# Adaptive-norm block with attention and routed experts: stack loads, peak products, idle products and weight loads reordered in the first stage

## The chip, the cores and the metric

The kernel runs on one core of one Trainium2 chip. The metric is the device time of one execution in microseconds, over all inputs as given; lower is better. Times are the median of three runs.

## The reference, cut to what matters

```python
x = L0_attn_x                                    # 2 x 1024 x 512, float32
mod = (silu(c) @ wmod).reshape(2, 6, 1, -1)
sa, ca, ga, sb, cb, gb = (mod[:, i] for i in range(6))
ga = (2 * (ga >= 0) - 1) * maximum(abs(ga), 0.25)          # gb likewise
h = layernorm(x) * (1 + ca) + sa
x = x + ga * attention(h)
h = layernorm(x) * (1 + cb) + sb
x = x + gb * routed_experts(h)
# attention(h): q = h @ Wq.T (4 query groups x 8 heads x 16), k, v = h @ Wk.T, h @ Wv.T (8 heads x 16)
#   a_dot = softmax(q k / 4) v
#   a_mem = sigma(q) @ memory / (sigma(q) @ memory_norm),  sigma = elu
#   out = a_dot * (1 - w) + a_mem * w,  w = sigmoid(memory_weight)
# routed_experts(h): top 2 of 8 experts, silu(h @ w0) * (h @ w1) @ wo, weighted and summed
```

## The kernel before

There are three programs one after the other: `project_and_attend`, `route` and `experts`. The change is in the first, and the order of its work is written out by hand, as one list of calls for each engine, tied by semaphores. Each engine and each DMA queue takes its own list in order. All plain loads and stores of this program are issued by SyncE (`sp`), on one queue.

**The first stage** turns the 16 tiles of 128 tokens into q, k, v and the memory part. It goes by quarters j = 0 to 3 of 512 tokens and in each by units n = 0 to 5: four blocks of 128 columns of q, one of k, one of v. `project(j, n)` (TensorE, line 937) is four steps of three matmuls (high and low parts of float32 values, as fp32r) into one of two PSUM banks. Then ScalarE takes `keep_q` (exponential and positive part, lines 578 and 579), `keep_high` (line 570) and `turned_slice` (line 563), and VectorE takes `keep_low` (line 769), `cut_exp` (line 776), `take_memory` and `low_slice` (line 752). `store_parts(j, n)` (SyncE, lines 298 and 300) writes the high and low parts of q and k to DRAM; the two buffers of each part alternate, so `keep_high` and `keep_low` of a unit wait for the store of the unit before the last. `turn_slice` (line 918) transposes the normalised rows of the next quarter, and `turn_v` (line 946) the values of the quarter before.

The memory part of a tile i: `remember(i)` on TensorE (line 954, four float32 products of 129 columns), `take_memory(i)` on VectorE (a reciprocal, line 784, and four products with the gate, line 787), and `add_memory(i)` on GpSimd (line 424), after `add_sigma` (line 420), which makes the left operand for `remember` of the next quarter. One memory tile is taken at each of the units 0 to 3 of quarters 1 to 3, the last four at the end of the stage. The gates are found by VectorE in quarter 0, stored to DRAM and spread over the partitions by SyncE (`spread_gates`, lines 350 and 353); `take_memory(0)` waits for the spread.

**Peaks.** The attention of a group (one batch and one head; 16 groups) subtracts the maximum of each score row. A first product makes the scores only to find that maximum: `score_peak(p)` (TensorE, line 968, two matmuls) into a PSUM slot and `find_peak(p)` (VectorE, line 798, a reduction over 1024 columns). A peak waits until its slot is free; the first 18 share one slot, later ones alternate between two. Both need the stacks of the group, which `load_stacks(g)` reads back from DRAM: for each of two halves a row of ones (first three groups only), and for each of three parts one DMA for k (32 KB) and one for q (256 KB), lines 308 to 316. Peaks 0 to 14 stand in the first stage: peak 0 behind projection (2,4), peaks 1 and 2 behind (2,5), and two behind each projection of quarter 3 (the first right behind the projection, the second behind `remember`). `load_stacks(0)` stands in SyncE's list after the stores of quarter 1. Peaks 15 to 23 stand in the tail, between the last `remember`s and the first scores.

When 16 peaks of a group are there, `turn_shift(g, c)` (line 977) transposes them, ScalarE and GpSimd cut them into a high and a low part (`keep_shift`, `rest_of_shift`), and `load_shift(g, c)` (SyncE, line 328) copies them into the stack.

**Attention** goes by s = 0 to 127 (eight steps k a group) and four heads h in each: `score(s, h)` (line 1044), a peak of the next group, and four products of `weigh` (line 1060) for the step before. For s = 0 there is nothing to weigh. Turned peaks, outputs and the rows of the second modulation go through the same three PSUM banks as the scores, in an order that `ring_of_scores` lists. The weights of the second modulation (`wmod_b`, three DMAs of 1 MB, line 385) are loaded by SyncE in group 0, ahead of `clear_slots` (line 358, 768 KB) and `load_shift(1, 0)`; `modulate_rows` (line 1081) uses them at group 1, step 3, and `find_gates_b` runs on GpSimd in group 2.

Of the kernel before, what the change touches and what calls it, by code (L numbers as in the profile page):

```python
# [128 lines left out]
def ring_of_scores():  # L129
# [9 lines left out]
    for s in range(GROUPS * STEPS):  # L139
        g, k = s // STEPS, s % STEPS  # L140
        for h in range(NQ):
            add("score", s, h, 0)
            add("score", s, h, 1)
            if h == 1:
                if k == 2:
                    add("shift", g, 1)
                if k == 6 and g + 1 < GROUPS:
                    add("shift", g + 1, 0)
                if (g, k) == (1, 3):
                    add("rows")  # L150
# [9 lines left out]
def lead_peaks(j, n):  # L160

    if j == 2 and n >= 4:
        return [0] if n == 4 else [1, 2]
    if j == 3:
        return [3 + 2 * n, 4 + 2 * n]
    return []


def project_and_attend(nc, core, m, dram):
# [50 lines left out]
    ps_out = core.psum[:, 3, :]  # L220
    slots = [core.psum[:, 4 + 2 * u:6 + 2 * u, :] for u in range(2)]
# [23 lines left out]
    part_stored = [core.sem(f"part_stored{u}") for u in range(2)]  # L245
    dve_own = core.sem("dve_own_a")
# [26 lines left out]
    with nc.Block() as block:  # L273
        @block.sync
        def _(sp):
# [25 lines left out]

            def load_stacks(g):

                b, h, u = g // NH, g % NH, g % BUFFERS
                for half, row in enumerate(HALVES):
                    keys = slice(b * SEQ + half * CHUNK, b * SEQ + (half + 1) * CHUNK)
                    if g < BUFFERS:
                        sp.dma_start(stack_k[u][row + PARTS_ROWS:row + SHIFTED_ROWS, :].bitcast(F32)
                                     .rearrange("p (a n) -> p a n", n=P),
                                     m.ones[0:2, None, :].to_broadcast([2, 4, P])).then_inc(stack_loaded[u], 16)  # L310
                    for part, (q_from, k_from) in enumerate(((HIGH, HIGH), (HIGH, LOW), (LOW, HIGH))):
                        rows = slice(row + part * DH, row + (part + 1) * DH)
                        of = slice(h * DH, (h + 1) * DH)
                        sp.dma_start(stack_k[u][rows, :].bitcast(F32),
                                     dram.k_parts[k_from, of, keys]).then_inc(stack_loaded[u], 16)
                        sp.dma_start(stack_q[u][rows, :, :, :].bitcast(F32),
                                     dram.q_parts[q_from, of, 2 * b:2 * b + 2]).then_inc(stack_loaded[u], 16)
# [59 lines left out]
            for g in range(GROUPS):  # L377
# [17 lines left out]
                if g == 1:  # L395
# [6 lines left out]
                if g == 3:  # L402
# [11 lines left out]
        def _(pool):  # L414
# [7 lines left out]
            def add_memory(i):  # L422
                pool.wait_ge(mem_used, i + 1)
                nc.gpsimd.tensor_tensor(m.x[:, i, :], m.x[:, i, :], mem_out[i % 2], ALU.add).then_inc(mem_added, 1)

            for j in range(QUARTERS):
                for n in range(NQ):
                    add_sigma(j, n)
                    if j:
                        add_memory(PER * (j - 1) + n)  # L430
            for i in range(TILES - PER, TILES):
                add_memory(i)

# [15 lines left out]

            def rest_of_shift(g, c):  # L450

                n = 2 * g + c
                pool.wait_ge(unit_free, place["shift", g, c] + 1)
                wait(pool, shift_loaded, 64 * (n - 1))
# [1384 lines left out]
```

## Time and profile before

| | us |
|---|---|
| median of three runs | 1715.34 (1707.16 to 1720.23) |
| the profiled execution | 1713.66 |
| its span | 1711.8 |
| TensorE busy in it | 1555.8 (91%) |
| VectorE, ScalarE, GpSimd busy | 902.5, 815.2, 560.1 |

All times of a trace are microseconds from the start of the span of one profiled execution. PE is TensorE's matmuls, PEld its weight loads, DVE VectorE, ACT ScalarE, POOL GpSimd, SPq SyncE's queue of DMA issues. "L798" is line 798 of the kernel. PEclk is the clock that TensorE was granted, where 1.00 is 2.4 GHz and 0.50 is 1.2 GHz. A row of a timeline gives the start, the busy time, engine, line and operation, what is written and read, the shape and the number of instructions, and in brackets how long the engine stood idle ahead of it and what ended that. Busy times of matmuls overlap, so the distance between two starts is what an instruction costs. A float32 matmul is recorded as two instructions.

### The profile page before, as it was taken

The page shows a single profiled execution, that of the slowest core. Times are in us where ns is not written, and L with a number is a line of the kernel's source. Part 1 is how long each engine was busy: PE and PEld are TensorE (multiplying, and loading weights), DVE is VectorE, ACT ScalarE, POOL GpSimd, SP SyncE. Part 2 cuts the span into 40 slices and gives each one's busy share as a digit, 9 for nine tenths or more (in the row PEclk, how much of TensorE's full clock was granted, in tenths as well). Part 3 has the DMA queues.
Part 4 walks back from the last instruction along what each step waited for, and adds up shares of the span by engine and source line. Part 5 has one row for each costly group of instructions (what it writes and reads, how often), then busy time and mean ns, then how long its engine had stood idle before and what let it go on. Part 6 is the DMA issues. An engine that isn't in the chain of part 4 may idle for free. (4 is left out here: it accounts for less than half of the span.)

```text
span 1711.8 us, 28433 instructions
## 1 busy us (share of the span) xinstructions
PE 1555.8 (91%) x10412; PEld 960.8 (56%) x10413; DVE 902.5 (53%) x1079; ACT 815.2 (48%) x1531; POOL 560.1 (33%) x371
## 2 busy tenths in 40 slices
PE   6888989999999999999965099999999999999994
PEld 2665333333333333333334078888888888888883
DVE  4557869999999999999654011121211111212115
ACT  3531668888888888888852011221212112211120
POOL 0223011512222222111101580447280808072855
PEclk8998789999999999999987599999999999999997
DMA  6354364445444444452263541405231404052436
GB/s 229 111 128 104 55 146 96 75 96 103 99 99 100 99 100 100 99 135 102 77 245 136 191 154 31 172 30 178 85 124 44 158 31 178 25 179 66 129 106 121
DMA packets 75086, 194.08 MB, mean 113 GB/s; under 512 B 10808, under 2 KB 13160, under 8 KB 73204
## 3 DMA queue, kind: packets, MB, share of 16 engines
q1 hardware_dynamic: 56340, 151.42, 33.1%
q0 software_dynamic: 7424, 20.98, 4.5%
q10 hardware_dynamic: 11232, 20.45, 3.6%
q8 instruction: 60, 0.98, 0.3%
q14 instruction: 30, 0.25, 0.1%
HBM read 123.29 MB, written 68.44 MB: 112 GB/s over the span
## 5 line engine op out<-in xcount | busy, mean ns | idle before, releaser
L798 DVE TENSOR_REDUCE arena<-psum 128x1 f32<-128x1024 f32 x512 | 624.7, 1222 | 75.6 <-PE psum L968 70.8
L671 ACT ACTIVATE arena<-psum 128x512 f32<-128x512 f32 x1024 | 555.6, 597 | 102.0 <-PE psum L1044 84.1
L1582 PE MATMUL psum<-w_parts,xT_parts 128*128 x1872 | 449.7, 396 | 2.9 <-DVE xT_parts L1706 1.7
L1582 PEld LDWEIGHTS psum<-w_parts,xT_parts 128*128 128x128 f32 x1872 | 348.1, 189 | 74.2 <-issue 3.5
L1060 PE MATMUL psum<-arena 128*32 128x256 f32 x4096 | 331.1, 395 | 8.8 <-ACT arena L642 8.2
L1044 PE MATMUL psum<-stack_q,stack_k 50*128 50x512 f32 x1024 | 271.2, 505 | 5.7 <-DMA stack_q<-shift_low 5.4
L1044 PEld LDWEIGHTS psum<-stack_q,stack_k 50*128 50x128 f32 x1024 | 106.0, 186 | 221.4 <-ACT arena L671 195.2
L968 PE MATMUL psum<-stack_k,stack_q 48*128 48x512 f32 x1024 | 220.4, 411 | 7.6 <-DVE arena L798 6.8
L1718 DVE TENSOR_TENSOR hidden<-hidden,psum 128x512 f32<-128x512 f32 x78 | 53.7, 688 | 295.7 <-PE psum L1582 295.7
L1712 DVE TENSOR_TENSOR hiddenT_parts<-psum,hiddenT_parts 128x512 fp32r<-128x512 f32 x78 | 53.9, 692 | 258.0 <-ACT hiddenT_parts L1663 258.0
L1060 PEld LDWEIGHTS psum<-arena 128*32 128x32 f32 x4096 | 82.5, 108 | 184.6 <-issue 125.1
L1433 POOL TENSOR_TENSOR w_parts<-w_raw,w_parts 128x4096 fp32r<-128x4096 f32 (+1 forms) x21 | 158.6, 7554 | 3.0
L455 POOL TENSOR_TENSOR shift_low<-arena,shift_high 16x128 fp32r<-16x128 f32 x32 | 14.2, 443 | 338.0 <-ACT arena L633 337.8
L1503 POOL CAST rest_parts<-rest_raw 128x2048 fp32r<-128x2048 f32 x8 | 15.2, 1894 | 333.4 <-DMA rest_raw<-in_wo 333.4
L1605 PE MATMUL psum<-w_parts,hiddenT_parts 128*128 x468 | 117.2, 399 | 7.3 <-issue 5.5
L1669 ACT COPY y_rows<-psum 128x512 f32<-128x512 f32 x39 | 22.9, 586 | 205.0 <-PE psum L1605 205.0
L1657 ACT ACTIVATE hidden<-psum 128x512 f32<-128x512 f32 x78 | 46.7, 599 | 140.3 <-PE psum L1582 140.3
L968 PEld LDWEIGHTS psum<-stack_k,stack_q 48*128 48x128 f32 x1024 | 103.7, 192 | 16.3 <-DVE arena L798 13.0
L1605 PE MATMUL psum<-rest_parts,hiddenT_parts 128*128 128x512 f32 x468 | 112.5, 390 | 0.0
L1663 ACT CAST hiddenT_parts<-psum 128x512 fp32r<-128x512 f32 x78 | 45.7, 587 | 126.7 <-PE psum L1592 97.8
L1605 PEld LDWEIGHTS psum<-w_parts,hiddenT_parts 128*128 128x128 f32 x468 | 85.3, 188 | 25.7 <-issue 9.2
L1649 ACT CAST xT_parts<-psum 128x512 fp32r<-128x512 f32 x39 | 22.9, 587 | 159.9 <-PE psum L1564 159.9
(177 smaller groups left out, 1302.5 us busy)
## 6 DMA issues: line engine op xcount, KB each, us to landing
w_raw<-in_w SPq DMA_DIRECT2D x14, 2048.0 KB, 10.0
stack_q<-q_parts SPq DMA_DIRECT2D x96, 256.0 KB
w_parts<-first_parts SPq DMA_DIRECT2D x2, 5120.0 KB, 22.3
slots_x<-arena SPq DMA_DIRECT2D x13, 768.0 KB, 3.8
slots_y<-arena SPq DMA_DIRECT2D x13, 768.0 KB, 8.3
x_rows<-slots_x ACTq DMA_DIRECT2D x39, 256.0 KB, 2.7
slots_y<-y_rows ACTq DMA_DIRECT2D x39, 256.0 KB, 2.0
rest_raw<-in_wo SPq DMA_DIRECT2D x8, 1024.0 KB, 6.0
```

What stands on the lines that cost most here:

```text
L671: nc.scalar.activation(probs[s % 2][:, half, h, :], unit_bank(unit), ACT.Exp, scale=DH ** -0.5).then_inc(unit_free, 1)
L798: nc.vector.tensor_reduce(peaks[:, g % 2, column:column + 1], slots[slot_of(p)].rearrange("p b n -> p (b n)"), AX, ALU.max, negate=True).t ...
L968: last = nc.tensor.matmul(slots[slot_of(p)][:, half, :], stack_q[g % BUFFERS][rows, c, head, s:s + P], stack_k[g % BUFFERS][rows, :], star ...
L1044: nc.tensor.matmul(unit_bank(unit + half), stack_k[u][rows, t * P:(t + 1) * P], stack_q[u][rows, c, h, :], start=True, stop=True).then_inc ...
L1060: last = nc.tensor.matmul(ps_out[32 * head:32 * head + 32, columns], values[g % 2][:, 4 * half + t, :], probs[s % 2][:, half, head, column ...
L1433: nc.gpsimd.tensor_tensor(low, raw, high, ALU.subtract)
L1582: last = nc.tensor.matmul(ps, xT[:, u, x_part, k, :], parts[:, buffer, at:at + CHUNK], start=k + p == 0, stop=k == KD - 1 and p == 2)
L1605: last = nc.tensor.matmul(ps_y, hiddenT_parts[c][:, h_part, k, :], w, start=c + k + p == 0, stop=c == 1 and k == 3 and p == 2)
L1657: nc.scalar.activation(hidden[:, c], ps_gate[c], ACT.Silu).then_inc(silu_ready, 1)
L1663: nc.scalar.copy(hiddenT_parts[c][:, HIGH], ps_hT[c].rearrange("p (k s) -> p k s", k=4)).then_inc(hT_ready, 1)
L1712: nc.vector.tensor_tensor(hiddenT_parts[c][:, LOW], ps_hT[c].rearrange("p (k s) -> p k s", k=4), hiddenT_parts[c][:, HIGH], ALU.subtract). ...
L1718: nc.vector.tensor_tensor(hidden[:, c], hidden[:, c], ps_up[c], ALU.mult).then_inc(hidden_ready, 1)
```

## The change

What it does, by engine:

- **SyncE**: the six pairs of `load_stacks(0)` are issued in twos behind the stores of (2,0), (2,1) and (2,2), after a wait for the store of (2,0); the load of the second modulation's weights moves from the middle of group 0 to its end, behind `load_shift(1, 0)`; the steps that use the rows move from group 1 to 2, the store of the gate from 3 to 4.
- **TensorE**: no peaks in quarter 2; in quarter 3 units 0 to 2 take two peaks, one after the projection's second step and one at the end of the unit, units 3 to 5 three, after the first and the third step and at the end. In the tail there is an idle product of 384 columns into an unused bank (`stay_busy`) behind most steps, and one more behind each peak of s = 0. `turn_v(3)` stands earlier, `modulate_rows` in group 2.
- **VectorE**: only the reciprocal is left of `take_memory` (`invert_memory`); all but the last peak of a unit are reduced ahead of `keep_low`, the last at the unit's end.
- **ScalarE**: the new `take_memory` scales the four products by the reciprocals, and waits for the gates' store, not for their spread. `keep_shift(0, 0)` stands between the last tiles.
- **GpSimd**: `add_memory` first multiplies by the gate, then adds; `rest_of_shift(0, 0)` stands behind tile 13; `find_gates_b` in group 3.

```diff
 def lead_peaks(j, n):
 
-    if j == 2 and n >= 4:
-        return [0] if n == 4 else [1, 2]
     if j == 3:
-        return [3 + 2 * n, 4 + 2 * n]
+        return [2 * n, 2 * n + 1] if n < 3 else [3 * n - 3, 3 * n - 2, 3 * n - 1]
     return []
...
+    ps_idle = core.psum[:, 0, 0:3 * P]
...
             for j in range(QUARTERS):
                 for n in range(V_BLOCK):
                     store_parts(j, n)
+                    if j == 2 and n < 3:
+                        if n == 0:
+                            for u in range(2):
+                                sp.wait_ge(part_stored[u], 32 * (5 + (u == 0)))
+                        for half, part in ((2 * n) // 3, (2 * n) % 3), ((2 * n + 1) // 3, (2 * n + 1) % 3):
+                            load_stack_part(0, half, part)
                 if j == 0:
                     spread_gates()
-                if j == 1:
-                    for u in range(2):
-                        sp.wait_ge(part_stored[u], 2 * 16 * 5)
-                    load_stacks(0)
...
                 if g == 0:
                     load_stacks(2)
-                    for t in range(3):
-                        sp.dma_start(wmod_b[:, t], wm[3 + t]).then_inc(wmod_b_loaded, 16)
...
                 if g + 1 < GROUPS:
                     load_shift(g + 1, 0)
+                if g == 0:
+                    for t in range(3):
+                        sp.dma_start(wmod_b[:, t], wm[3 + t]).then_inc(wmod_b_loaded, 16)
...
             def add_memory(i):
+                if i == 0:
+                    pool.wait_ge(gates_spread, 32)
                 pool.wait_ge(mem_used, i + 1)
+                nc.gpsimd.tensor_tensor(mem_out[i % 2], mem_out[i % 2], gate_mem[:, i // TPB, :], ALU.mult)
+                pool.drain()
                 nc.gpsimd.tensor_tensor(m.x[:, i, :], m.x[:, i, :], mem_out[i % 2], ALU.add).then_inc(mem_added, 1)
...
+            def take_memory(i):
+
+                if i == 0:
+                    act.wait_ge(gates_stored, 32)
+                act.wait_ge(den_ready, i + 1)
+                wait(act, mem_added, i - 1)
+                for g in range(NQ):
+                    last = nc.scalar.activation(mem_out[i % 2][:, g * KV:(g + 1) * KV], ps_mem[:, g, 0:KV], ACT.Copy,
+                                                scale=m.mem_den[:, g:g + 1])
+                last.then_inc(mem_used, 1)
...
+            def invert_memory(i):
 
                 dve.wait_ge(mem_psum, i + 1)
-                wait(dve, mem_added, i - 1)
-                if i == 0:
-                    dve.wait_ge(gates_spread, 32)
-                own.done(nc.vector.reciprocal(m.mem_den[:, :], ps_mem[:, :, KV]))
-                own.sync()
-                for g in range(NQ):
-                    last = nc.vector.scalar_tensor_tensor(
-                        mem_out[i % 2][:, g * KV:(g + 1) * KV], ps_mem[:, g, 0:KV], m.mem_den[:, g:g + 1],
-                        gate_mem[:, i // TPB, g * KV:(g + 1) * KV], ALU.mult, ALU.mult)
-                last.then_inc(mem_used, 1)
+                wait(dve, mem_used, i)
+                nc.vector.reciprocal(m.mem_den[:, :], ps_mem[:, :, KV]).then_inc(den_ready, 1)
...
                     led = lead_peaks(j, n)
-                    if led:
-                        find_peak(led[0])
+                    for p in led[:-1]:
+                        find_peak(p)
                     if n < V_BLOCK:
                         keep_low(j, n)
...
-                    for p in led[1:]:
+                    for p in led[-1:]:
                         find_peak(p)
...
-            def project(j, n):
+            def project(j, n, led):
...
+                    if len(led) == 2 and k == 1:
+                        score_peak(led[0])
+                    if len(led) == 3 and k in (0, 2):
+                        score_peak(led[k // 2])
                 last.then_inc(block_psum, 1)
...
+            def stay_busy():
+
+                nc.tensor.matmul(ps_idle, m.ident, m.consts[:, 0:3 * P], start=True, stop=True)
+
+            pe.wait_ge(low_ready, TILES)
             remember(TILES - 4)
+            stay_busy()
             score_peak(IN_FIRST_STAGE)
+            stay_busy()
+            turn_v(QUARTERS - 1)
             remember(TILES - 3)
+            stay_busy()
...
             for p in range(IN_FIRST_STAGE + 3, LEAD):
                 score_peak(p)
+                stay_busy()
...
                     if s:
                         weigh(s - 1, h // 2, h % 2)
+                    else:
+                        nc.tensor.matmul(ps_out[:, 0:3 * P], m.ident, m.consts[:, 0:3 * P], start=True, stop=True)
```

## Rows read from the trace of the kernel before

**Rows 1.** Stretch, busy PE, PEld, DVE, ACT, POOL, then PEclk, DMA share, GB/s.
```profile
155.00:191.00 36.00, 31.21 (x135) 16.82 (x137) 27.25 (x39) 10.48 (x21) 6.87 (x11) 0.53 0.39 51
```
**Rows 2.** Waits from 54 to 90 us: total, times, longest.
```profile
DVE mem_den L784 <- DMA gate_att<-gates_a: 5.4, 1, 5.4
```
**Rows 3.** Timeline of TensorE, quarter 1.
```profile
67.05 0.66 PE L918 MATMUL psum<-consts,mod 128*128 128x128 f32 x4 [2.42 <-DVE mod L743]
67.54 1.77 PE L954 MATMUL psum<-arena 128*128 128x129 f32 x8
...
74.89 1.13 PE L954 MATMUL psum<-arena 128*128 128x129 f32 x8 [1.48 <-DVE arena L787]
...
87.92 0.63 PE L946 MATMUL psum<-consts,arena 128*128 128x128 f32 x4 [0.87 <-DVE hT_parts L752]
```
**Rows 4.** Timeline of TensorE, quarter 2 and the start of quarter 3.
```profile
98.42 1.13 PE L954 MATMUL psum<-arena 128*128 128x129 f32 x8
99.31 0.48 PE L937 MATMUL psum<-hT_parts,wqkv_high 128*128 128x512 f32 x1
...
112.18 2.06 PE L954 MATMUL psum<-arena 128*128 128x129 f32 x8 [5.32 <-POOL arena L420]
...
123.17 0.50 PE L968 MATMUL psum<-stack_k,stack_q 48*128 48x512 f32 x2 [1.32 <-DVE arena L798]
123.60 0.50 PE L937 MATMUL psum<-hT_parts,wqkv_high 128*128 128x512 f32 x1
```
**Rows 5.** Timelines of SyncE's queue and ScalarE; DMA issues by line.
```profile
90.75 0.85 SPq L308 DMA_DIRECT2D stack_k<-consts  x1
...
97.95 0.42 SPq L298 DMA_DIRECT2D q_parts<-part_high  x1
...
108.97 0.69 ACT L570 ACTIVATE part_high<-psum,arena 128x512 fp32r<-128x512 f32 x1 [5.36 <-DMA q_parts<-part_low]
...
q_parts<-part_low SPq DMA_DIRECT2D x12, 256.0 KB, 2.0
```
**Rows 6.** One microsecond in which only stores were on the queue.
```profile
107.00:108.00 1.00, 0.00 (x0) 0.00 (x0) 0.00 (x0) 0.00 (x0) 0.00 (x0) 1.00 1.04 381
```
**Rows 7.** Timelines of TensorE and VectorE, units (3,0) and (3,1).
```profile
126.55 0.50 PE L968 MATMUL psum<-stack_k,stack_q 48*128 48x512 f32 x2
...
128.53 0.75 DVE L769 SCALAR_TENSOR_TENSOR part_low<-psum,arena,part_high 128x512 fp32r<-128x512 f32 x1 [0.21 <-ACT part_high L570]
...
129.53 0.18 DVE L784 RECIPROCAL mem_den<-psum 128x4 f32<-128x4 f32 x1
...
130.79 1.21 DVE L798 TENSOR_REDUCE arena<-psum 128x1 f32<-128x1024 f32 x1
...
132.06 0.50 PE L968 MATMUL psum<-stack_k,stack_q 48*128 48x512 f32 x2 [0.20 <-DVE arena L798]
```
**Rows 8.** Timeline of TensorE, the tail and the first scores.
```profile
155.46 1.20 PE L954 MATMUL psum<-arena 128*128 128x129 f32 x8
...
175.20 0.80 PE L1044 MATMUL psum<-stack_q,stack_k 50*128 50x512 f32 x2
...
190.68 0.50 PE L1044 MATMUL psum<-stack_q,stack_k 50*128 50x512 f32 x2
...
193.58 0.50 PE L1044 MATMUL psum<-stack_q,stack_k 50*128 50x512 f32 x2
...
194.23 0.64 PE L1060 MATMUL psum<-arena 128*32 128x256 f32 x8
194.80 0.50 PE L1044 MATMUL psum<-stack_q,stack_k 50*128 50x512 f32 x2
```
**Rows 9.** Timelines of SyncE's queue and TensorE, groups 0 and 1.
```profile
204.58 8.45 SPq L358 DMA_DIRECT2D slots_x<-arena  x1
...
226.37 0.79 PE L1044 MATMUL psum<-stack_q,stack_k 50*128 50x512 f32 x2 [5.37 <-DMA stack_q<-shift_low]
...
235.01 0.50 PE L1044 MATMUL psum<-stack_q,stack_k 50*128 50x512 f32 x2
```

More of the change, by code:

```diff
@@ new lines, in load_stack_part @@
+            def load_stack_part(g, half, part):
+                b, h, u = g // NH, g % NH, g % BUFFERS
+                row = HALVES[half]
+                keys = slice(b * SEQ + half * CHUNK, b * SEQ + (half + 1) * CHUNK)
+                if g < BUFFERS and part == 0:
+                    sp.dma_start(stack_k[u][row + PARTS_ROWS:row + SHIFTED_ROWS, :].bitcast(F32)
+                                 .rearrange("p (a n) -> p a n", n=P),
+                                 m.ones[0:2, None, :].to_broadcast([2, 4, P])).then_inc(stack_loaded[u], 16)
+                q_from, k_from = ((HIGH, HIGH), (HIGH, LOW), (LOW, HIGH))[part]
+                rows = slice(row + part * DH, row + (part + 1) * DH)
+                of = slice(h * DH, (h + 1) * DH)
+                sp.dma_start(stack_k[u][rows, :].bitcast(F32),
+                             dram.k_parts[k_from, of, keys]).then_inc(stack_loaded[u], 16)
+                sp.dma_start(stack_q[u][rows, :, :, :].bitcast(F32),
+                             dram.q_parts[q_from, of, 2 * b:2 * b + 2]).then_inc(stack_loaded[u], 16)
@@ L319, in load_shift @@
+            def load_stacks(g):
+                for half in range(2):
+                    for part in range(3):
+                        load_stack_part(g, half, part)
             def load_shift(g, c):
@@ L430, in _, with rest_of_shift @@
                         add_memory(PER * (j - 1) + n)
+            def rest_of_shift(g, c):
+                n = 2 * g + c
+                pool.wait_ge(unit_free, place["shift", g, c] + 1)
+                wait(pool, shift_loaded, 64 * (n - 1))
+                nc.gpsimd.tensor_tensor(shift_low[0:16, n % 2, :], shift_raw[n % 2][0:16], shift_high[0:16, n % 2, :],
+                                        ALU.subtract).then_inc(shift_low_ready, 1)
             for i in range(TILES - PER, TILES):
                 add_memory(i)
+                if i == TILES - 3:
+                    rest_of_shift(0, 0)
             pool.wait_ge(mem_psum, TILES)
@@ L590, in keep_v, with keep_shift @@
                 nc.scalar.copy(v[:, PER * j:PER * (j + 1), :], ps_hT[1].rearrange("p (t n) -> p t n", t=PER)).then_inc(v_kept, 1)
+            def take_memory(i):
[7 more added lines that the diff above has]
+                last.then_inc(mem_used, 1)
+            def keep_shift(g, c):
+                n, unit = 2 * g + c, place["shift", g, c]
+                act.wait_ge(unit_full, unit + 1)
+                wait(act, shift_loaded, 64 * (n - 1))
+                wait(act, shift_low_ready, n - 1)
+                nc.scalar.copy(shift_high[0:16, n % 2, :], unit_bank(unit)[0:16, 0:P])
+                nc.scalar.copy(shift_raw[n % 2][0:16], unit_bank(unit)[0:16, 0:P]).then_inc(unit_free, 1)
             keep_row(SCALE_A)
@@ L623, in _ @@
                         keep_v(j - 1)
+            take_memory(TILES - 4)
             keep_v(QUARTERS - 1)
-            def keep_shift(g, c):
-                n, unit = 2 * g + c, place["shift", g, c]
-                act.wait_ge(unit_full, unit + 1)
-                wait(act, shift_loaded, 64 * (n - 1))
-                wait(act, shift_low_ready, n - 1)
-                nc.scalar.copy(shift_high[0:16, n % 2, :], unit_bank(unit)[0:16, 0:P])
-                nc.scalar.copy(shift_raw[n % 2][0:16], unit_bank(unit)[0:16, 0:P]).then_inc(unit_free, 1)
+            take_memory(TILES - 3)
+            keep_shift(0, 0)
+            take_memory(TILES - 2)
+            take_memory(TILES - 1)
             def keep_output(g, c):
@@ L1032, in _ @@
                 score_peak(p)
+                stay_busy()
             def score(s, h):
```

61 lines of the change are left out of this document (20 added, 41 removed).

## The prediction, made before the changed kernel was run

> **What bounds the kernel now.** I read the busy time by stages first. The change touches the first stage (up to 175 us on the span's clock) and the first two groups of attention. One stretch shows what is wrong there: from 155 to 191 us the granted clock was 0.53 though TensorE was busy 31.2 of 36 us [rows 1]. So TensorE is what everything waits for, and part of the time it runs at the lower of its two levels (1.2 instead of 2.4 GHz). Then I read the waits and TensorE's timeline for its pauses.
>
> - VectorE waits 5.4 us for the spread of the gates in `take_memory(0)` [rows 2]; TensorE feels 1.48 us of it in `remember(1)`, and 0.87 us more at `turn_v(0)`, where the low part of a slice is late behind the same engine [rows 3].
> - At 112.18 TensorE resumes after a pause of 5.32 us [rows 4]. `load_stacks(0)` is issued from 90.75 on, and the store of (2,0) only at 97.95, behind its 14 DMAs; ScalarE's `keep_high(2,2)` needs that store landed and starts at 108.97, 5.36 us late [rows 5].
> - At 226.37 the first score of group 1 starts after 5.37 us, waiting for the shift rows; SyncE had queued the 3 MB of modulation weights and a slot clearing ahead, and the issue of that clearing alone took 8.45 us [rows 9].
>
> **The change part by part.** "Quarter 2 (n)" is projection unit (2,n). Zero is the trace's clock.
>
> 1. *Gates.* VectorE no longer waits for the spread; ScalarE waits only for the 4 KB stores ahead of the spread, and GpSimd takes the gate product. The pauses of 1.48 and 0.87 us go [rows 3]: **-2.35**. What hides the rest: ScalarE gets four 128-column activations per tile, a new operation. Bounds: 0.69 us each, which is a 512-column activation [rows 5], to a quarter of that, 0.17, by columns; I take 0.2, so 0.8 us a unit. Its chain per unit is then 1.98 us to the high part, 1.22 us in VectorE [rows 7] and 0.8, together 4.0 against a TensorE period of some 4.1, so it hides; at 0.69 each it would add up to 1.9 us a unit for eight units, which is the far bound. GpSimd goes from 2.6 to 3.9 us a unit, also under 4.1.
>
> 2. *Stack loads between the stores.* The pause of 5.32 us goes. After it the clock was low: `remember` took 2.06 us at 112.18 where the one at 98.42 took 1.13 [rows 4], and the projection behind it lost, I estimate, two thirds of that again: 1.55 together. **-6.9.** What is late next: SyncE waits for store (2,0) (issued about 96.7, landed 98.8), then two parts, a store pair, two parts, a store pair, two parts. The price of a part: from first issue 90.75 to 108.97 is 18.2 us; less the 2.0 us that a lone store takes and 1.4 for the store pair (256 KB at 381 GB/s is 0.7 us) leaves 14.8 for six parts, 2.4 each [rows 5, 6]. Transfers: 100.6 to 105.3, store (2,1) to 106.7, parts to 111.4, store (2,2) to 112.8, parts to 117.4. `keep_high(2,3)` needs (2,1) at 107.5: free. `keep_high(2,4)` needs (2,2) at 110.5 and gets it near 113: 2.4 us, of which projection (3,0) feels **+0.75**, since (2,5) and `turn_v` lie between. Peak 0 now stands after the second step of (3,0), at 116.0, and the last stack part lands near 117.6: **+1.6** (0 to 3).
>
> 3. *Peaks out of quarter 2.* three `score_peak` of 0.43 us (123.17 to 123.60), and a pause of 1.32 between the last two [rows 4]: **-2.6**.
>
> 4. *Quarter 3.* Peaks 0 to 14 all use one PSUM slot, so each waits until VectorE has reduced the one before. TensorE's own work per unit falls, but look at the order on VectorE: reduce A (inside the projection), `keep_low`, `cut_exp`, reciprocal, and only then reduce B (the unit's last peak). Let P be the end of a projection. `keep_low` starts at P+1.98 (126.55 to 128.53), the reciprocal is over at P+3.2 (129.75), a reduction takes 1.21 and TensorE goes on 0.06 later (130.79 to 132.06) [rows 7]. So B's slot is free at P+4.44. TensorE wants it for the next A at P+2.8 (`remember` 0.89, B 0.43, two steps 1.45): it stands 1.7 us in the middle of a projection. The unit becomes 4.44 + peak 0.43 + two steps 1.49 = 6.36. Before, it was 5.37 to 5.5, for two peaks each.
>  From n=3 there are three peaks a unit and A stands after one step: wanted at P+2.1, free at P+4.44, a pause of 2.36, then A 0.43, two steps 1.49, B 0.43, one step 0.80: 7.59. Unit 4 has no `cut_exp`: its last peak is free at P+2.78, then 3.15 to P5, and 1.03 to the end of peak 14. Sum from the start of (3,0): 1.49 + 1.92 + 2 x 6.36 + 2 x 7.59 + 2.78 + 3.15 + 1.03 = 38.3, against 31.86 (123.60 to 155.46 [rows 4, 8]): **+6.4**.
>  Clock: after a pause of 2.42 us TensorE was at the lower level (`remember` 1.77), after 1.48 us it was not (1.13) [rows 3]. I take a fall at the two pauses of 2.36 and none at those of 1.7; each costs a little over what it cost in part 2, 1.75 us: **+3.5** (0 to 7).
>  The Trainium skill (TensorE: Matmul & The Clock Gate, "A second HAM failure mode: psum-queue depth-cycling") tells of a kernel whose brief pauses between groups of matmuls made the clock swing between its levels. By it the pauses of 1.7 us would each cost a fall as well. The trace shows full speed after 1.48 us, so the sum doesn't use it.
>
> 5. *Tail and idle products.* An idle product is 384 columns; `remember` takes 0.89 us for 4 x 129 columns [rows 4], so 0.66 us, and 1.3 at the lower level. From the end of peak 14: four `remember` 3.4, eight idle products 5.3, three peaks 1.3, `turn_v` and `turn_shift` 0.6: 10.6; ScalarE's last `take_memory` ends near 10.9. GpSimd's products (2.7 us a tile) are ahead of that, as it needs only tile 13 added (7.8). Then six peaks paced by VectorE's 1.14 us: the first score starts at 17.2, against 19.74 (155.46 to 175.20 [rows 8]): **-2.6**. The shift rows, behind `load_stacks(1)`, land near 15: covered by 2 us.
>  Then 175.20 to 190.68, 15.5 us, was nine heads, most at 2.16 (8.64 us for four from 226.37 on [rows 9]); at full clock a head is 1.22 (193.58 to 194.80), of which score and peak take 0.65 (to 194.23) [rows 8]. With an idle product in each of the first four (0.65 + 0.66 = 1.31) it is 5.3 + 6.1 = 11.4. **-4.1.** That needs the full clock to be held; the six peaks with their idle products fill 1.0 of each 1.14 us.
>
> 6. *Weights a group later.* `load_shift(1,0)` goes ahead of the 3 MB: the 5.37 us go, and four heads at the lower level (226.37 to 235.01, 8.64 us) become 4.9 [rows 9, 8]: **-9.1**. What is late next: 3.1 MB at 381 GB/s are 8.2 us [rows 6], then `load_stacks(3)`, some 13, then the shift rows of (1,1), which land about 2 us ahead of their score. `modulate_rows`, its copies and `find_gates_b` move by a group unchanged: nothing.
>
> **Sum:** -2.35 - 6.9 + 0.75 + 1.6 - 2.6 + 6.4 + 3.5 - 2.6 - 4.1 - 9.1 = -15.4. The profiled execution took 1713.66 (span 1711.8), so 1698.3. The median is 1.7 above it: **1700**, 0.9% under before. About 1% (17 us) is what a measurement of this kernel can tell from no change; its three runs span 13 us.
>
> **Rivals.**
> - *No fall of the clock in quarter 3* (R1): 3.5 us less, 1696.5. For: projections are dense work. Against: 2.42 us was enough once.
> - *All four mid-projection pauses drop the clock* (R2): 3.5 more, 1703.5. For: each peak beside the pause is thin work. The skill's page above is this case.
> - *The slot is not what paces quarter 3* (R3): if B were reduced as soon as its product is there, a unit would be 4.6 to 5.4 us and quarter 3 some 30 instead of 38.3, without falls: 12 us less, 1688. Against: the order of calls on VectorE.
> - *A transfer takes the place of the ones removed* (R4): if the parts between the stores move as slowly as 3 us each, or the shift rows of (1,1) come behind the weights, 3 to 8 us come back: 1706. The cover is only 2 us.
> - *The low clock stays* (R5, slower than before). Place: from the first 1.7 us pause to the first scores. At the lower level everything of TensorE doubles and the idle products with it: quarter 3 goes to about 57 (+15 over my sum), the tail from 17.2 to 33 (eight idle products 10.6 and six peaks at 2.0), and the heads lose their 4: about 1735. It decides once the low stretches give back 15.4 us, which is about half of quarter 3 and tail together. For: the stretch before stayed low for over 30 us though TensorE was busy 87% of it [rows 1]. Against: dense work brought it back within 4 us in both cases of rows 3 and 4.
>
> **How the numbers follow.** Forecast 0.42, R1 0.22, R2 0.11, R3 0.09, R4 0.08, R5 0.08. Faster by over 1% means under 1698.2: a third of the forecast's own spread (1695 to 1705), most of R1, all of R3: 0.41. Slower by over 1%: R5, 0.07. Within 1%: 0.52. The range takes R1, R2, R4 and most of the bounds in and leaves out R5 and the better half of R3: 1689 to 1711.
>
> **What would show it.** `take_memory(0)`'s wait gone and TensorE without pause from 74 to 110; L570 at (2,4) waiting about 2 us for a store; in quarter 3 pauses of 1.7 and then 2.4 us ahead of `score_peak`, released by the reduction, and the sixth unit ending 38 to 43 us after the first began; clock near 1.0 from the tail on; no pause at the first score of group 1. Wrong would be: peaks in quarter 3 that start without a pause (then it is faster), or a clock near 0.5 in the tail (then it is slower), or a pause at the second half of group 1.

## The result, and the profile after

| | before | after |
|---|---|---|
| median | 1715.34 | **1699.58** (1696.38 to 1701.92) |
| ratio, 95% interval | | 0.9915 [0.9886, 0.9944] |
| profiled execution, its span | 1713.66, 1711.8 | 1699.58, 1697.8 |

The kernel is 0.85% faster: predicted 1700 (1689 to 1711). The sum agrees with the total better than its terms do, so the terms come first.

To compare terms, both traces are cut at five points of the same work: U, the first transposes of quarter 1's slice (67.05 [rows 3], now 65.24); the start of projection (3,0) (123.60 [rows 4], now 113.17); T, the tail's first `remember` (155.46 [rows 8], now 154.62); the first score (175.20, now 174.47); the tenth head (190.68, now 186.72); and E, the last products of `weigh` (866.13, now 853.54).

| Stretch | before | after | difference | predicted |
|---|---|---|---|---|
| U to projection (3,0) | 56.55 | 47.93 | -8.6 | -11.1 |
| (3,0) to T | 31.86 | 41.45 | +9.6 | +11.5 |
| T to first score | 19.74 | 19.85 | +0.1 | -2.6 |
| first score to tenth head | 15.48 | 12.25 | -3.2 | -4.1 |
| tenth head to E | 675.45 | 666.82 | -8.6 | -9.1 |
| U to E | 799.08 | 788.30 | **-10.8** | **-15.4** |

The remaining 3.2 us of the 14.0 between the spans lie ahead of U (1.8) and behind E (1.4), where the code is the same. So by these two profiles the change is worth about 11 us, not 15 (the interval of the ratio, 10 to 20 us, holds both), and part of the agreement in the total is luck.

The granted clock in quarter 3, in the tail and in the first scores; in the last two stretches together it was 0.53 before [rows 1] (columns as there):

```profile
113.00:155.00 42.00, 32.48 (x141) 20.99 (x142) 22.30 (x28) 13.97 (x32) 15.28 (x12) 0.96 0.25 88
155.00:175.00 20.00, 19.20 (x87) 10.06 (x85) 12.62 (x14) 5.42 (x19) 11.94 (x15) 1.00 0.73 92
175.00:191.00 16.00, 16.00 (x121) 6.13 (x121) 14.06 (x12) 13.06 (x26) 0.68 (x2) 1.00 0.01 2
```

TensorE runs at full clock through tail and first scores. It now stands idle in quarter 3: 32.48 us busy of 42.

TensorE's timeline, from quarter 1 to the first peak (answers to [rows 3, 4]):

```profile
65.73 1.77 PE L980 MATMUL psum<-arena 128*128 128x129 f32 x8
...
71.44 1.06 PE L980 MATMUL psum<-arena 128*128 128x129 f32 x8
...
76.16 1.13 PE L980 MATMUL psum<-arena 128*128 128x129 f32 x8 [0.47 <-POOL arena L429]
...
94.82 1.13 PE L980 MATMUL psum<-arena 128*128 128x129 f32 x8
...
99.15 1.13 PE L980 MATMUL psum<-arena 128*128 128x129 f32 x8
...
103.48 1.13 PE L980 MATMUL psum<-arena 128*128 128x129 f32 x8
...
108.12 0.63 PE L972 MATMUL psum<-consts,arena 128*128 128x128 f32 x4 [0.73 <-issue]
...
113.17 0.47 PE L959 MATMUL psum<-hT_parts,wqkv_high 128*128 128x512 f32 x1 [1.68 <-DVE part_low L799]
...
116.15 0.50 PE L994 MATMUL psum<-stack_k,stack_q 48*128 48x512 f32 x2 [1.37 <-DMA stack_q<-q_parts]
```

The pauses of 1.48, 0.87 and 5.32 us are gone. In their place: a unit takes 4.33 us (94.82, 99.15, 103.48) where it took 4.11, and three pauses stand at the seam to quarter 3 (the 0.73 at 108.12 ends when VectorE's late `low_slice` is over, at 108.02). One of 0.47 us is new at `remember(2)`: its row names GpSimd, but ScalarE's `take_memory(1)` was over only at 76.02, and in reduce_first the same pause is put down to ScalarE. ScalarE and VectorE beside these units (answers to [rows 5, 7]), first ScalarE, then VectorE, then GpSimd:

```profile
94.55 0.70 ACT L591 ACTIVATE arena<-psum,arena 128x512 f32<-128x512 f32 x1
...
97.86 1.14 ACT L612 ACTIVATE arena<-psum,mem_den 128x128 f32<-128x128 f32 x4 [0.88 <-DVE mem_den L812]
98.88 0.70 ACT L591 ACTIVATE arena<-psum,arena 128x512 f32<-128x512 f32 x1
...
105.48 0.69 ACT L583 ACTIVATE part_high<-psum,arena 128x512 fp32r<-128x512 f32 x1 [0.98 <-DMA q_parts<-part_low]
...
111.45 0.69 ACT L583 ACTIVATE part_high<-psum,arena 128x512 fp32r<-128x512 f32 x1 [2.89 <-DMA q_parts<-part_low]
```
```profile
96.44 0.75 DVE L799 SCALAR_TENSOR_TENSOR part_low<-psum,arena,part_high 128x512 fp32r<-128x512 f32 x1 [2.30 <-ACT part_high L583]
97.11 0.63 DVE L806 TENSOR_SCALAR arena<-arena 128x512 f32<-128x512 f32 x1
```
```profile
96.16 1.29 POOL L437 TENSOR_TENSOR x_tokens<-x_tokens,arena 128x512 f32<-128x512 f32 x1
```

ScalarE is the pacer: from `keep_q` to `keep_low` 1.89 us (94.55 to 96.44), from there to the new `take_memory` 1.42 (to 97.86), and `take_memory` 1.02 (to 98.88), together 4.33. `cut_exp` (line 806) takes 0.63 us while GpSimd adds beside it.

TensorE's timeline in quarter 3, and VectorE's in its second unit:

```profile
122.49 0.50 PE L994 MATMUL psum<-stack_k,stack_q 48*128 48x512 f32 x2 [1.35 <-DVE arena L820]
...
128.85 0.51 PE L994 MATMUL psum<-stack_k,stack_q 48*128 48x512 f32 x2 [1.33 <-DVE arena L820]
...
135.19 0.50 PE L994 MATMUL psum<-stack_k,stack_q 48*128 48x512 f32 x2 [2.04 <-DVE arena L820]
...
142.87 0.49 PE L994 MATMUL psum<-stack_k,stack_q 48*128 48x512 f32 x2 [2.04 <-DVE arena L820]
...
145.28 0.80 PE L994 MATMUL psum<-stack_k,stack_q 48*128 48x512 f32 x2
...
148.16 0.50 PE L994 MATMUL psum<-stack_k,stack_q 48*128 48x512 f32 x2
```
```profile
126.51 0.75 DVE L799 SCALAR_TENSOR_TENSOR part_low<-psum,arena,part_high 128x512 fp32r<-128x512 f32 x1 [2.25 <-ACT part_high L583]
...
127.60 1.19 DVE L820 TENSOR_REDUCE arena<-psum 128x1 f32<-128x1024 f32 x1
```

The peak whose reduction starts at 127.60 was made at 125.42. VectorE stood idle for 2.25 us ahead of `keep_low`, with that reduction next but three in its list. From one such pause to the next it is 6.36 and 6.34 us, then 7.68, and 7.47 from 142.87 to the next (150.34). The clock falls once, behind the second pause of 2.04 (peaks 0.80 at 145.28, 0.50 again at 148.16).

The tail, the first scores and group 1 on TensorE (answers to [rows 8, 9]), then SyncE's queue, first in quarter 2 (answer to [rows 5]), then in group 0 (answer to [rows 9]):

```profile
154.62 1.16 PE L980 MATMUL psum<-arena 128*128 128x129 f32 x8
155.62 0.81 PE L1043 MATMUL psum<-consts 128*128 128x384 f32 x2
156.36 0.51 PE L994 MATMUL psum<-stack_k,stack_q 48*128 48x512 f32 x2
...
166.86 0.50 PE L994 MATMUL psum<-stack_k,stack_q 48*128 48x512 f32 x2 [0.80 <-ACT arena L612]
167.30 0.91 PE L1043 MATMUL psum<-consts 128*128 128x384 f32 x2
168.14 0.49 PE L994 MATMUL psum<-stack_k,stack_q 48*128 48x512 f32 x2
...
174.47 0.49 PE L1081 MATMUL psum<-stack_q,stack_k 50*128 50x512 f32 x2
...
186.72 0.50 PE L1081 MATMUL psum<-stack_q,stack_k 50*128 50x512 f32 x2
...
217.00 0.50 PE L1081 MATMUL psum<-stack_q,stack_k 50*128 50x512 f32 x2
...
221.94 0.50 PE L1081 MATMUL psum<-stack_q,stack_k 50*128 50x512 f32 x2
```
```profile
95.13 0.85 SPq L308 DMA_DIRECT2D stack_k<-consts  x1
...
211.10 0.59 SPq L334 DMA_DIRECT2D stack_q<-shift_low  x1
211.73 2.79 SPq L415 DMA_DIRECT2D arena<-in_wmod  x3
```

An idle product costs 0.74 us (155.62 to 156.36), and 0.84 behind a peak (167.30 to 168.14), so the last six peaks stand 1.27 us apart and are no longer paced by VectorE's 1.14. Group 1's first score (217.00) starts without a pause, and its first four heads take 4.94 us.

### The profile page after: what moved, and what is told of

The parts are those of the page before. It is cut to its first block and busy times, and to the rows that moved or that the text cites. A ratio compares the mean times of both kernels' runs of the same rounds, so it can differ in the third digit from the quotient of the medians.

```text
span 1697.8 us, 28551 instructions
## 1 busy us (share of the span) xinstructions
PE 1551.3 (91%) x10448; PEld 954.9 (56%) x10449; DVE 887.5 (52%) x1015; ACT 832.8 (49%) x1595; POOL 580.8 (34%) x387
## 5 line engine op out<-in xcount | busy, mean ns | idle before, releaser
L1097 PE MATMUL psum<-arena 128*32 128x256 f32 x4096 | 327.2, 391 | 9.0 <-ACT arena L673 8.5
L1081 PE MATMUL psum<-stack_q,stack_k 50*128 50x512 f32 x1024 | 266.0, 498 | 0.3 <-ACT arena L687 0.2
L994 PE MATMUL psum<-stack_k,stack_q 48*128 48x512 f32 x1024 | 214.4, 401 | 10.2 <-DVE arena L820 8.0
```

Of the source, the lines that this page charges most:

```text
L994: last = nc.tensor.matmul(slots[slot_of(p)][:, half, :], stack_q[g % BUFFERS][rows, c, head, s:s + P], stack_k[g % BUFFERS][rows, :], star ...
L1081: nc.tensor.matmul(unit_bank(unit + half), stack_k[u][rows, t * P:(t + 1) * P], stack_q[u][rows, c, h, :], start=True, stop=True).then_inc ...
L1097: last = nc.tensor.matmul(ps_out[32 * head:32 * head + 32, columns], values[g % 2][:, 4 * half + t, :], probs[s % 2][:, half, head, column ...
```

## The experiments

Differences by profile are of U to E, against 788.30 in the changed kernel; those by median are against its 1699.58. The experiments ran later than the changed kernel, in two sets on two chips, each set beside new runs of the kernel before (medians 1712.44 and 1712.53), and each ratio is to those; the changed kernel's own is 0.9915 [0.9886, 0.9944]. The intervals of loads_back and no_idle overlap it, so that these two edits are worth some 4 us rests on the rows of single profiles. staggered, memory_back and no_gate_product are the second set.

**reduce_first**: the last peak of a unit is reduced ahead of `keep_low` too.

```diff
-                    for p in led[:-1]:
+                    for p in led:
                         find_peak(p)
...
-                    for p in led[-1:]:
-                        find_peak(p)
```

> The changed kernel with one edit: VectorE reduces every peak of a unit of quarter 3 ahead of keep_low, the unit's last one too. Theory: quarter 3 is paced by the peak slot, because the last peak of a unit is reduced only behind keep_low, cut_exp and the reciprocal; each of units 1 and 2 loses 1.4 us and each of units 3 and 4 2.0 us in the middle of a projection. With the edit the last peak is free about 2.7 us after the projection's end instead of 4.4, the pauses of 1.35 and 2.04 us shrink below 0.5, and the time from the first peak of (3,0) to the first remember of the tail goes from 38.5 us to about 31; the whole is 6 to 8 us under the changed kernel, some 1692. Rival: quarter 3 is paced by TensorE and ScalarE together and the slot only shows where the time is spent; then keep_low starts later, the pause moves to the next projection's wait for part_low, and the total stays within 2 us of the changed kernel.

1689.91 (1685.96 to 1692.15), 0.9873 [0.9852, 0.9894]; 9.7 us under the changed kernel by median, 10.7 by profile.

```profile
116.17 1.13 PE L978 MATMUL psum<-arena 128*128 128x129 f32 x8
117.23 0.50 PE L992 MATMUL psum<-stack_k,stack_q 48*128 48x512 f32 x2
...
121.40 1.13 PE L978 MATMUL psum<-arena 128*128 128x129 f32 x8
...
124.28 0.50 PE L992 MATMUL psum<-stack_k,stack_q 48*128 48x512 f32 x2 [0.42 <-DVE arena L820]
```
```profile
117.77 1.22 DVE L820 TENSOR_REDUCE arena<-psum 128x1 f32<-128x1024 f32 x1 [1.81 <-PE psum L992]
118.91 0.74 DVE L799 SCALAR_TENSOR_TENSOR part_low<-psum,arena,part_high 128x512 fp32r<-128x512 f32 x1
```

The peak of 117.23 is reduced from 117.77 on, ahead of `keep_low`, and its slot is free when TensorE comes. A unit takes 5.23 us (116.17 to 121.40), first peak to T 31.5 us instead of 38.5, and the clock is 1.00 from 111 to 200 us. From (3,0) to T it is 33.4 us, against 31.9 before and 41.5 in the changed kernel: the place of one call on VectorE is most of what quarter 3 cost, 8.0 us. The other 3.2 of the 10.7 lie between U and (3,0), where the code is that of the changed kernel, and are not the edit's (see "Open" below).

**staggered**: reduce_first, and the stack parts spread: two behind the store of (1,4), one behind each of (2,0) to (2,3).

```diff
-                    if j == 2 and n < 3:
-                        if n == 0:
-                            for u in range(2):
-                                sp.wait_ge(part_stored[u], 32 * (5 + (u == 0)))
-                        for half, part in ((2 * n) // 3, (2 * n) % 3), ((2 * n + 1) // 3, (2 * n + 1) % 3):
-                            load_stack_part(0, half, part)
+                    if (j, n) == (1, V_BLOCK - 1):
+                        for u in range(2):
+                            sp.wait_ge(part_stored[u], 32 * 5)
+                        load_stack_part(0, 0, 0)
+                        load_stack_part(0, 0, 1)
+                    if j == 2 and n < 4:
+                        load_stack_part(0, (n + 2) // 3, (n + 2) % 3)
```

> The changed kernel with two edits: every peak of a unit of quarter 3 is reduced ahead of keep_low, and the stack parts are issued two behind the store of (1,4), after a wait for the stores of quarters 0 and 1, and one behind each of the stores of (2,0) to (2,3), instead of in twos behind (2,0) to (2,2). Theory: the last part then lands near 110 on the trace's clock, so that the waits for a store at keep_high(2,3) and keep_high(2,4) (0.98 and 2.89 us on ScalarE, 1.68 us on TensorE ahead of projection (3,0)) and the wait for the stack at the first peak (1.37 us) both go: 2 to 3 us under the kernel with the first edit alone, some 13 us and more than 1% under the changed kernel's time less 4, near 1687. Rival: TensorE stays paced by ScalarE's units of 4.33 us in quarter 2 and the stores behind the first two parts come late instead: within 1 us of the kernel with the first edit alone, 1690.

1685.63 (1683.21 to 1688.72), 0.9826 [0.9785, 0.9867]: the fastest version, 14 us under the changed kernel. TensorE's waits from 65 to 140 us (total, times, longest):

```profile
PE psum L939 <- DVE mod L774: 2.4, 1, 2.4
PE psum L993 <- DVE arena L821: 1.3, 3, 0.4
```

Nothing waits for a stack or a store any more. But reduce_first's own profile had only 1.01 and 0.28 us of such pauses, and U to E differs by 0.6 us (776.97 against 777.56), while the medians differ by 4.3 across two chips and their intervals touch. The first `remember` was at the lower clock in staggered (1.81 us) and at full clock in reduce_first (1.06). From the second on, staggered is 1.5 us shorter to (3,0) (38.6 against 40.2) and 0.4 from there to T, near the 2 to 3 that were expected. That the two beat the changed kernel is shown; what the spreading adds rests on this pair of profiles.

**loads_back**: `load_stacks(0)` whole behind quarter 1 again, the rest as changed.

```diff
                 if j == 0:
                     spread_gates()
+                if j == 1:
+                    for u in range(2):
+                        sp.wait_ge(part_stored[u], 2 * 16 * 5)
+                    load_stacks(0)
```

> The changed kernel with load_stacks(0) issued in one piece after the stores of quarter 1, as before. Theory: keep_high(2,2) waits about 5 us for a store behind 14 DMAs and TensorE pauses about 5 us with 1.5 us at the lower clock behind it, while the two pauses that the new order brought (1.68 us ahead of projection (3,0), 1.37 us at its first peak) go: 3 to 4 us above the changed kernel. Rival: the new waits and the pause are worth the same and the difference is under 1.5 us.

1703.72 (1703.23 to 1705.07), 0.9949 [0.9929, 0.9968]: 4.1 more by median, 3.7 by profile.

```profile
110.34 2.06 PE L978 MATMUL psum<-arena 128*128 128x129 f32 x8 [6.46 <-POOL arena L427]
```

The stall (6.46 us where some 5 were expected) and the low clock behind it are back, and the pauses ahead of (3,0) and the first peak are gone. So part 2 was worth 4 us net, where its terms were -6.9 + 0.75 + 1.6 = -4.55.

**weights_back**: the second modulation's weights ahead of `load_shift(1, 0)` again.

```diff
                     load_stacks(2)
+                    for t in range(3):
+                        sp.dma_start(wmod_b[:, t], wm[3 + t]).then_inc(wmod_b_loaded, 16)
...
-                if g == 0:
-                    for t in range(3):
-                        sp.dma_start(wmod_b[:, t], wm[3 + t]).then_inc(wmod_b_loaded, 16)
```

> The changed kernel with the three weight loads of 1 MB issued where they were before, ahead of the slot clearing and of load_shift(1,0). Theory: the pause of some 5.4 us at the first score of group 1 returns and the first four heads after it run at the lower clock (3.7 us): about 9 us above the changed kernel. Rival: the pause came from the slots' order on the queue and not from these 3 MB, or the load costs its time elsewhere in the new place: then the difference is under 4 us.

1708.85 (1701.14 to 1714.66), 0.998 [0.9958, 1.0002]: 9.3 more by median, and first score to E 10.3 more (689.39 against 679.07).

```profile
217.09 0.80 PE L1080 MATMUL psum<-stack_q,stack_k 50*128 50x512 f32 x2 [5.07 <-DMA stack_q<-shift_low]
```

The pause and the low clock behind it (a score 0.80 us) are back. This edit is most of what the change gains.

**no_idle**: without the idle products.

```diff
             def stay_busy():
 
-                nc.tensor.matmul(ps_idle, m.ident, m.consts[:, 0:3 * P], start=True, stop=True)
+                return
...
-                    else:
-                        nc.tensor.matmul(ps_out[:, 0:3 * P], m.ident, m.consts[:, 0:3 * P], start=True, stop=True)
```

> The changed kernel without any idle product, in the tail and in the first scores. Theory: the clock falls in the tail as it did before the change, six peaks and nine heads run at the lower level for part of the way, the time from the tail's first remember to the tenth head stays about the same in the tail (19 to 20 us, since an idle product of 0.75 to 0.84 us costs what it gives there) and loses 3 to 4 us in the heads: 3 to 5 us above the changed kernel. Rival: the idle products only cost time, because the clock would hold without them after quarter 3: then this kernel is 3 us or more below the changed one (each peak with an idle product takes 1.27 us against 1.14, each of the first four heads 1.51 against 1.2, and the tail's first part is shorter).

1703.82 (1698.68 to 1713.14), 0.9946 [0.9916, 0.9977]: 4.2 more by median, 3.1 by profile.

```profile
155.00:175.00 20.00, 12.27 (x61) 7.42 (x62) 12.44 (x15) 6.20 (x21) 11.84 (x15) 0.77 0.75 92
175.00:191.00 16.00, 16.00 (x87) 6.49 (x85) 11.27 (x10) 10.26 (x20) 0.00 (x0) 0.54 0.00 0
```
```profile
174.18 0.79 PE L1081 MATMUL psum<-stack_q,stack_k 50*128 50x512 f32 x2 [1.69 <-DMA stack_q<-shift_low]
```

The low clock is back. The idle products make the tail longer (T to first score 19.85 against 18.66 here) and win 4.3 us back behind it (first score to E 679.07 against 683.40). The row of 174.18 shows a limit that they had hidden: the shift rows land 18.66 us after T.

**memory_back**: `take_memory`'s four products and the gate on VectorE again; GpSimd's product and ScalarE's `take_memory` are left out.

```diff
             def add_memory(i):
-                if i == 0:
-                    pool.wait_ge(gates_spread, 32)
                 pool.wait_ge(mem_used, i + 1)
-                nc.gpsimd.tensor_tensor(mem_out[i % 2], mem_out[i % 2], gate_mem[:, i // TPB, :], ALU.mult)
-                pool.drain()
...
             def take_memory(i):
 
-                if i == 0:
-                    act.wait_ge(gates_stored, 32)
...
+                return
...
             def invert_memory(i):
 
                 dve.wait_ge(mem_psum, i + 1)
-                wait(dve, mem_used, i)
-                nc.vector.reciprocal(m.mem_den[:, :], ps_mem[:, :, KV]).then_inc(den_ready, 1)
+                wait(dve, mem_added, i - 1)
+                if i == 0:
+                    dve.wait_ge(gates_spread, 32)
+                own.done(nc.vector.reciprocal(m.mem_den[:, :], ps_mem[:, :, KV]))
+                own.sync()
+                for g in range(NQ):
+                    last = nc.vector.scalar_tensor_tensor(
+                        mem_out[i % 2][:, g * KV:(g + 1) * KV], ps_mem[:, g, 0:KV], m.mem_den[:, g:g + 1],
+                        gate_mem[:, i // TPB, g * KV:(g + 1) * KV], ALU.mult, ALU.mult)
+                last.then_inc(mem_used, 1)
```

> The changed kernel with take_memory back on VectorE, gate product included, and its wait for the spread of the gates. Theory: the pause of 1.5 us at remember(1) and some 0.9 us at turn_v(0) return; the units of quarters 1 and 2 go from 4.33 us back to 4.11 (1.5 us less in all); in quarter 3 the four products stand between the reciprocal and the last peak's reduction, so the slot is free 1.05 us later in each of four units (4 us more, and pauses of 2.4 and 3.1 us, after which the clock falls more often): 5 to 8 us above the changed kernel. Rival: the new ScalarE work costs what it saves and the difference is under 2 us.

1708.9 (1703.73 to 1711.37), 0.9973 [0.9953, 0.9993]: 9.3 more by median, 7.4 by profile.

```profile
72.41 1.13 PE L977 MATMUL psum<-arena 128*128 128x129 f32 x8 [1.18 <-DVE arena L806]
...
122.00 0.50 PE L991 MATMUL psum<-stack_k,stack_q 48*128 48x512 f32 x2 [2.53 <-DVE arena L817]
...
137.64 0.80 PE L991 MATMUL psum<-stack_k,stack_q 48*128 48x512 f32 x2 [3.22 <-DVE arena L817]
```

The pause for the gates is back, and in quarter 3 three of the four mid-projection pauses are 1.1 to 1.2 us longer (2.53, 3.22 and 3.10 where there were 1.35, 2.04 and 2.04), since the four products stand between the reciprocal and the last reduction. Of the 7.4 us, 6.8 lie between (3,0) and T, where the clock also fell three times and not once. Between U and (3,0) it takes 47.65 us, against 47.93 in the changed kernel: there the pauses that are back and the shorter units cancel. So moving the products was worth 7 us in quarter 3, which now waits for VectorE's list, and nothing in the stretch where part 1 counted its 2.35. The prediction counted their absence inside part 4 and never named what they would have cost there. Its units in quarter 2 took 4.13 to 4.15 us.

**no_gate_product**: GpSimd's product with the gate is left out. Its wait for the spread stayed in, unlike what the expectation says.

```diff
                 pool.wait_ge(mem_used, i + 1)
-                nc.gpsimd.tensor_tensor(mem_out[i % 2], mem_out[i % 2], gate_mem[:, i // TPB, :], ALU.mult)
-                pool.drain()
```

> The changed kernel without GpSimd's product with the gate in add_memory and without its wait for the spread: this leaves the gate out of the memory part. Theory: the units of quarters 1 and 2 take 4.33 us because VectorE's cut_exp comes under GpSimd's add (0.63 us instead of 0.42) and delays the reciprocal and with it ScalarE's take_memory, on which ScalarE's next unit waits; without the product the add is over before cut_exp starts, cut_exp takes 0.42 again and the units 4.1. Rival: the four 128-column activations (1.02 us) alone make ScalarE's chain longer than TensorE's unit: then the units stay above 4.25 with cut_exp at 0.42. The Trainium skill (SBUF: State Buffer) says that the two engines share one pair of ports, held by one instruction at a time; that is a sentence beside the theory and gives it no number.

One run, 1698.91; U to E is 0.6 us less.

```profile
95.87 0.42 DVE L804 TENSOR_SCALAR arena<-arena 128x512 f32<-128x512 f32 x1
```
```profile
96.42 1.14 ACT L610 ACTIVATE arena<-psum,mem_den 128x128 f32<-128x128 f32 x4 [0.67 <-DVE mem_den L810]
```

GpSimd is done at 94.79 here, `cut_exp` takes 0.42 again, ScalarE's wait shrinks from 0.88 to 0.67, and units take 4.14 to 4.15 us. So what lengthened the unit from 4.11 to 4.33 was GpSimd's work beside `cut_exp`; the four activations alone do not. U to (3,0) is 1.65 us shorter than in the changed kernel; little of it is left at E because the clock fell twice in quarter 3 and not once, and (3,0) to T took 1.35 us more.

## Why the prediction was right, and where it was not

1. *Gates: -2.35 predicted.* The pauses went, but the gain by `remember(5)` was 1.79, and each unit after it cost 0.22 more. The step that failed is "together 4.0 against a period of some 4.1, so it hides". Measured for a unit of quarter 2: 1.89 + 1.42 + 1.02 = 4.33. The 0.8 for four activations is 1.02, and VectorE's 1.22 is 1.42, as `cut_exp` is 0.21 longer beside GpSimd. A margin of 0.1 us from an unseen operation was no margin. By memory_back, nothing of this part was left at (3,0).
2. *Stack loads: -6.9 + 0.75 + 1.6.* The stall went. ScalarE then waited twice for a store: 2.89 us at (2,4) (predicted 2.4) and 0.98 at (2,3), which the prediction took as free; the first peak waited 1.37 for the stack (1.6). The sizes come near by two errors that cancel. First, the times of this part leave out the 2.35 us that part 1 takes away, so the first stack part was issued 1.9 us sooner than predicted (96.9 on the clock of before, against 98.8). Second, from there (95.13) to the landing of the store of (2,1), about 105.4, it is 10.3 us where the sum has 7.9; behind it the price was as predicted, 2.3 a part (less 1.4 for a store pair: to 111.4 and 116.1). Why the first two parts were slower is open.

   So the stores landed as late as predicted, but ScalarE asked for them sooner: 3.87 us of waits, not 2.4. TensorE felt 0.73 + 1.68 = 2.4 us of it, not 0.75; the cover of "(2,5) and `turn_v`" was 1.46, about the 1.65 assumed, and it was the wait that was mis-sized. This (1.7 us), the longer units (two and a half times 0.22) and the 0.56 that part 1 lacked make 2.8; 0.3 came back elsewhere, and (3,0) started 2.5 us later than predicted.
3. *Peaks out of quarter 2: -2.6.* None stands there now, and nothing speaks against the term; it was not tried alone.
4. *Quarter 3: +6.4 and +3.5.* The mechanism held: reduce_first takes it away, and quarter 3 falls by 8.0 us. Units were 6.36 as predicted, and 7.68 against 7.59; the pauses were 1.35 and 2.04 instead of 1.7 and 2.36, as the work between them took 0.3 longer. The clock fell once, not twice, and for 1.3 us instead of 1.75: the stretch behind the second pause of 2.04 took 7.47 with a fall and 6.13 in weights_back, where there was none. So the clock's term was 1.3, not 3.5. R2 is out: neither of the pauses of 1.33 and 1.35 us dropped the clock, and one of the two of 2.04 did. The Trainium skill (TensorE: Matmul & The Clock Gate, "A second HAM failure mode: psum-queue depth-cycling") tells of a kernel in which brief pauses between groups of matmuls made the clock swing; here the longer pair did so once, the shorter pair did not. Two readings were slightly off and change little: 3.2 + 1.21 + 0.06 is 4.47, not 4.44, and the units of before were 5.2 to 5.5 us, not 5.37 to 5.5.
5. *Tail and heads: -2.6 and -4.1.* The clock was held, and no_idle shows that the idle products do it. The size failed: an idle product was taken by its columns as 0.66 and is 0.74 to 0.84. So the six peaks are paced by peak and idle product, 1.27 us, and the first four heads take 1.51 instead of 1.31; ScalarE's last tile released TensorE 12.2 us after T, not 10.9. The sum itself was 0.5 short as well: 10.9 and six times 1.14 make 17.7, not 17.2. These three, 0.5 + 1.3 + 0.8, are the 2.65 us by which 19.85 is over 17.2, and the tail gained nothing. "The shift rows land near 15, covered by 2 us" was wrong as well (18.66): shorter idle products could have gained 1.2 us there at most.
6. *Weights: -9.1.* 235.01 - 190.68 = 44.33 became 221.94 - 186.72 = 35.22, which is -9.1; weights_back gives 9.3 to 10.3. The second half of group 1 does not wait, so R4 is out here; its slow parts came in part 2, but only for the first two.

Of the rivals, R1 was half true (one fall), R3's place was right, its price too high (12 against 8.0), and this order of calls excludes it, and R5 did not happen: the clock was 1.00 from 155 to 820 us. By the table the misses ahead of (3,0) cost 2.5 us, those of part 5 3.6 and the rest of attention 0.5, and part 4 gave 1.9 back: 4.6 from -15.4 to -10.8. The 3.2 us of code that is the same in both hid most of that in the total: 1698.3 was predicted for the profiled execution and 1699.58 measured. The 1.7 us between profile and median, which the sum adds, were nothing in this kernel, where both are 1699.58; that brought 1700 still closer, by luck.

Open: ahead of (3,0) the runs scatter by 3 us with the same code (U to (3,0): 47.93 in the changed kernel, 44.82 in weights_back, 44.75 in reduce_first). In the last two the first `remember` found the full clock, which is 1.6 of the 3.1 us (U to the second `remember`: 6.20 against 4.59), and the seam's pauses were shorter; why the clock stood differently at U was not tried.

## What to carry to other kernels

A single-slot buffer is freed by one call in its consumer's list: look at what that call stands behind before moving more producers in front of it (one call's place was worth 8 us here, most of what the whole change gained). Where a wait is predicted to be covered, add up all the waits on that chain and take the slack off once (0.98 + 2.89 less 1.46 here), and carry the gain of each part into the times of the next: a consumer that comes sooner waits longer for a transfer that does not. Work moved to an engine with 0.1 us to spare is not hidden, and an edit can be worth nothing in the stretch where it was counted and 7 us in another that waits for the same engine's list.

## What the hardware showed that was not expected

- `cut_exp` on VectorE, 0.42 us, took 0.63 when GpSimd's add ran from 96.16 to 97.45 and it began at 97.11, and 0.42 when GpSimd was idle. The Trainium skill (SBUF — State Buffer, "Who interferes with whom") says that a VectorE instruction in a two-port mode and GpSimd hold a shared port pair one at a time, so the later one stands still. The trace agrees in kind: GpSimd was first, and of the 0.34 us that the two overlapped `cut_exp` lost 0.21 and ended 0.29 after the add. That `cut_exp` runs in such a mode is shown by no row.
- Over the profiles of the changed kernel, no_idle, loads_back, weights_back and no_gate_product, TensorE's pauses of 2.02 to 2.04 us in quarter 3 were followed by a fall of the clock in 7 of 10 cases, at a price of 1.3 to 1.5 us each (6.13 against 7.47 behind the second, 7.68 against 9.18 behind the first in no_idle); none of the ten that lasted 1.33 to 1.35 us was. The same pause in the same code was followed by a fall in one profile and not in another, and a prediction has to give it a chance and not a yes or no.
